# Attention kernel: weighted-value runs at the end of each section, runs of sums behind every second one

**Profile.** The page is one execution under the profiler, slowest core; times in us unless marked ns, Lnnn a source line. Parts: engine busy times, 40 slices in busy tenths (PEclk is TensorE's granted clock), DMA queues, the critical chain, the costliest instruction groups (busy, mean ns, idle before and its releaser), DMA issues. The chain is left out here.

```text
span 3563.3 us, 54833 instructions
## 1 busy us (share of the span) xinstructions
PE 3407.3 (96%) x19242; PEld 1385.6 (39%) x19242; DVE 2514.6 (71%) x4052; ACT 2145.6 (60%) x2523; POOL 1651.1 (46%) x808
## 2 busy tenths in 40 slices
PE   6999997999999999999999999979879999799999
PEld 3444443333333333333333333324434444344444
DVE  6777776777777777777777777737754454477775
ACT  3444442577777777777677777655645555566664
POOL 0000001588787887887887887876631111000000
PEclk9999998899999999999999999999989999899999
DMA  5454544232332332322323323128754544566553
GB/s 199 156 179 160 176 154 124 73 90 62 89 89 68 89 83 71 92 74 80 91 66 88 89 62 90 52 90 311 282 202 182 200 188 187 234 244 241 228 212 118
DMA packets 218566, 495.52 MB, mean 139 GB/s; under 512 B 46290, under 2 KB 79954, under 8 KB 191578
## 3 DMA queue, kind: packets, MB, share of 16 engines
q1 hardware_dynamic: 205328, 442.84, 37.2%
q10 hardware_dynamic: 13056, 50.33, 3.7%
HBM read 256.09 MB, written 186.67 MB: 124 GB/s over the span
## 5 line engine op out<-in xcount | busy, mean ns | idle before, releaser
L911 DVE TENSOR_REDUCE p_half_max<-p_scores 128x1 f32<-128x512 f32 x2048 | 1286.6, 684 | 364.5 <-PE p_scores L1037 349.6
L878 POOL TENSOR_TENSOR p_pair_sum<-p_probT 128x1024 f32<-128x1024 f32 x512 | 1205.4, 2362 | 342.9 <-ACT p_probT L1004 342.7
L1004 ACT ACTIVATE p_probT<-p_scoresT 128x1024 f32<-128x1024 f32 x1024 | 1007.2, 1022 | 321.9 <-PE p_scoresT L1059 215.5
L1037 PE MATMUL p_scores<-p_kq 96*128 96x512 f16 x2048 | 699.7, 387 | 10.2 <-DMA p_kq<-p_hi_lo 10.0
L1056 PE MATMUL p_scoresT<-p_kq 106*128 106x512 f16 x2048 | 640.7, 379 | 7.3 <-ACT p_probT L1004 7.2
L1065 PE MATMUL p_acc<-p_probT,p_v 128*32 128x512 f32 x4112 | 506.7, 599 | 0.0
L1037 PEld LDWEIGHTS p_scores<-p_kq 96*128 96x128 f16 x2048 | 190.4, 97 | 583.9 <-DVE p_half_max L911 339.1
L1518 PE MATMUL p_acc<-p_hi,all_win 128*128 128x512 f16 x1024 | 389.9, 381 | 12.5 <-POOL p_lo L1423 12.5
L1518 PE MATMUL p_acc<-p_lo,all_win 128*128 128x512 f16 x1024 | 389.7, 381 | 0.0
L1469 DVE TENSOR_REDUCE p_high<-p_g 128x1 f32<-128x2048 f32 x64 | 146.3, 2286 | 247.1 <-ACT p_g L1500 247.1
L1500 ACT ACTIVATE p_g<-p_acc,p_b_in,p_alpha 128x512 f32<-128x512 f32 x256 | 193.6, 776 | 174.4 <-PE p_acc L1518 174.3
(11 more groups left out here) (193 smaller groups left out, 4305.9 us busy)
## 6 DMA issues: line engine op xcount, KB each, us to landing
h_s<-p_g SPq DMA_DIRECT2D x64, 1024.0 KB, 3.9
p_h<-h_s SPq DMA_DIRECT2D x64, 1024.0 KB, 8.1
p_kq<-p_hi_lo SPq DMA_DIRECT2D x384, 128.0 KB, 2.4
p_x<-x SPq DMA_DIRECT2D x34, 1024.0 KB, 6.6
p_oT<-oT_s SPq DMA_DIRECT2D x36, 512.0 KB, 4.5
p_raw<-xnT_s SPq DMA_DIRECT2D x17, 1024.0 KB, 6.8
end_recip<-recip_s SPq DMA_DIRECT2D x65, 256.0 KB
p_ctx<-ctxT SPq DMA_DIRECT2D x16, 1024.0 KB, 6.9
```

The source lines that it names most:

```text
L878: pool.tensor_tensor(pair_sum[:, p, j:j + 2, :], probT[:, p % 2, j:j + 2, 0, :], probT[:, p % 2, j:j + 2, 1, :], ALU.add).then_inc(s_pre, 2)
L911: dve.tensor_reduce(half_max[:, par, j * 4 + n // 2, n % 2:n % 2 + 1], scores[:, u % 3, :], axis=AX.X, op=ALU.max, negate=True).then_inc(s ...
L1004: act.activation(probT[:, p % 2, j, :, :], scoresT[:, j % 2, :, :], ACT.Exp).then_inc(s_exp, 1)
L1037: pe.matmul(scores[:, u % 3, :], kq[par][0:QK, 1, j, (blk % 2 * 4 + qt) * P:(blk % 2 * 4 + qt + 1) * P], kq[par][0:QK, 0, j, half * CH:(ha ...
```

**Old kernel.**

| what | value |
|---|---|
| time, median of 3 | 3562.25 us |
| profiled execution: its own time, its span | 3565.28 us, 3563.3 us |
| busy in the span: TensorE, VectorE, ScalarE, GpSimd | 96%, 71%, 60%, 46% |
| busy in 1200 to 1400 us (200 us in attention): TensorE, VectorE, ScalarE, GpSimd | 199.93, 157.75, 144.00, 165.08 us |
| granted TensorE clock in that stretch | 1.00 |
| VectorE's reduction and reciprocal of the sums, in one block of the timeline | 1314.51 to 1314.97 us |
| ScalarE's exponential, 1024 of them | 1022 ns each |
| GpSimd's addition of a pair, 512 of them | 2362 ns each |

**Task.**

```python
qh = split_heads(q @ Wq + bq); kh = split_heads(k @ Wk + bk); vh = split_heads(v @ Wv + bv)
logits = einsum('bhqd,bhkd->bhqk', qh, kh) / sqrt(32)
tril = jnp.tril(jnp.ones((S, S)))
logits = logits + jnp.log(tril * 1e-09 + 1e-09)
attn = jax.nn.softmax(logits, axis=-1)
out = einsum('bhqk,bhkd->bhqd', attn, vh)
x = x + out_merged @ Wo + bo
x = x + ffn(layernorm(x))     # weights to 8 bits, activations to 16 bits
```

**Change tried.** The run of weighted values moves from the third to the fourth step in the first and third section, so that it is behind the fourth step in all sections. The sums move from behind the first step of the second and fourth section to directly behind that section's run of weighted values. `turn_maxima` stays behind the third step of the third section, but no longer stands within a run of weighted values. ScalarE's evacuations and the order of the banks follow.

```diff
@@ attend: place
-                if p % 2 == 1 and n == 1 and blk * 4 + p < BLOCKS * 4 + 2:
+                if p % 2 == 1 and n == 7 and blk * 4 + p < BLOCKS * 4 + 2:
                     place[blk, "sums", p // 2] = len(by_dve)
@@ scalar
-                        if step == 2:
+                        if step == 3:
                             evacuate_pv(blk)
-                        if p % 2 == 1 and j == 0:
+                        if p % 2 == 1 and j == 3:
                             evacuate_sums(blk, p // 2)
@@ tensor
-                        if p % 2 == 1 and j == 0:
-                            sums(blk, p // 2, blk * 16 + 8 * (p // 2) + 8)
-                        if j == (2 if p % 2 == 0 else 3):
+                        if p == 2 and j == 2 and blk + 1 < BLOCKS:
+                            turn_maxima(place[blk, "maxima"], blk + 1)
+                        if j == 3:
                             if p == 1:
                                 pe.wait_ge(s_raw, blk + 1)
                                 if blk % 2 == 0:
                                     pe.wait_ge(s_v[blk // 2 % 2], blk // 4 * 16 + 16)
                             pe.wait_ge(s_exp, blk * 16 + (p * 4 + 2))
                             pv(v_par, last_p, 0)
-                            if p == 2 and blk + 1 < BLOCKS:
-                                turn_maxima(place[blk, "maxima"], blk + 1)
                             pv(v_par, last_p, 1).then_inc(s_pv, 1)
+                            if p % 2 == 1:
+                                sums(blk, p // 2, blk * 16 + 8 * (p // 2) + 8)
```

**Predicted.** TensorE was taken as the bound, with VectorE's maxima a second limit behind it. Per two blocks, 1.84 us plus 0.74 us for reciprocals gave 2.58 us, +83 us over 32 pairs, 3645 us, shaded to 3635 us, range 3592 to 3660 us.

**After the run.** Change in run time: +2.0%.

| | us |
|---|---|
| before, median of 6 | 3563.66 (3560.02 to 3565.34) |
| changed, median of 6 | 3636.6 (3633.73 to 3640.2) |
| ratio | 1.0205, 95% interval 1.0193 to 1.0218 |
| profiled execution of the changed kernel: span | 3634.4 |

The change makes the kernel slower by 73 us. Nearly all of it lies in attention: VectorE takes its first maximum at 607.5 us and starts its last at 2333.8 us before, at 606.9 and 2404.3 us after, 71 us more.

A forecast was written before the change was run, and what follows sets the result against it.

The forecast's parts named there:

- the splitting of the maxima: Third section: two VectorE jobs of 0.28 us and a lone-matmul wait enter the burst, lengthening it 0.6 us, against 0.2 before.
- VectorE is the second limit: Attention's score tiles: VectorE's maxima at 0.62 us each and three banks make eight tiles take 4.04 us, against 3.75 unhindered.
- With the diagonal the wait: Sections with diagonal matmuls: TensorE's wait for VectorE's maxima is only about 0.1 us.
- TensorE's pace: Score bursts: TensorE makes two tiles and four matmuls in about 0.86 us.
- Joining two runs saves 0.23 us: Float32 runs, six a block becoming four: each joining saves 0.14 us of drain and 0.09 us of entry, twice a block.
- The reciprocals cost about 0.4 us a block: Fourth section: VectorE's reciprocals, 0.46 us together, fall into the burst and lengthen it about 0.4 us; 0.74 us per two blocks.
- ScalarE and GpSimd have slack: Over a block, neither engine was expected to limit the kernel; no cost was given.
- Sum: Two blocks: 1.84 us without reciprocals plus 0.74 us for them, 2.58 us; 32 pairs give +83 us, 3645 us.
- The shading: The summed 3645 us was lowered a little, to 3635 us, as some waits will overlap.
- The rival of the forecast: VectorE's waits hide behind TensorE's work; only joined runs count, 3549 us; chance of faster by over 0.2%: 0.09.

**Why the prediction was right.**

The forecast was 3635 us with a range of 3592 to 3660 us; measured were 3636.6 us. The main cause of the loss is that TensorE has to wait for VectorE's row maxima: the change gathers the float16 score tiles into bursts of eight between float32 runs, three score banks let TensorE get only three tiles ahead, and VectorE needs 0.62 us a tile. The number that shows it: with the maxima taken over half of each tile (0.42 us in place of 0.68 us for one), the change brought 11 us (3538.3 against 3549.6 us), while with whole maxima it cost 73 us (3636.6 against 3563.7 us). 84 us of the difference hang on the length of VectorE's maxima. One step of the account had the right size for a wrong reason: the splitting of the maxima, below.

Point by point:

- *VectorE is the second limit, and float32 runs are its time to catch up.* Borne out. Eight tiles without the diagonal were put at 4.04 us against 3.75 us unhindered; they took 3.99 us, and 3.68 us with halved maxima. With the diagonal the wait was put at 0.1 us; it is about 0.18 us (4.23 us against 4.05 us with halved maxima), so this term was too small. TensorE's pace was read loosely: the 0.86 us are a step of four matmuls in all, two of them score tiles, and not two tiles and four matmuls.
- *Joining two runs saves 0.23 us.* Keeping them apart, with halved maxima in both, cost 30.5 us over 128 joinings, 0.24 us each.
- *The splitting of the maxima (two small VectorE jobs on what a lone float32 matmul has turned), with its wait for the lone float32 matmul, moves into the burst and lengthens the third section by 0.6 us, against 0.2 us before.* The number holds, the reason does not. With the turn of the maxima and the splitting put back into the run of weighted values the kernel took 3610.3 us, 26 us less, which is the 0.4 us a block; and the third section of the changed kernel was 0.60 us longer than one of eight tiles alone (4.83 against 4.23 us). But the tiles behind the turn wait only for maxima that VectorE takes ahead of the splitting, which ends at 1310.71 us, 1.9 us before the next section's first tile. The 0.60 us are the lone matmul's own price (0.42 us with halved maxima) and about 0.18 us because it takes one of three banks in the burst. That a sum for the splitting gave the same 0.6 us was luck.
- *The reciprocals cost about 0.4 us a block.* Moved back into a float32 run by themselves they gave 22 us, 0.34 us a block (3614.7 us). Slightly over-sized.
- *ScalarE and GpSimd have slack.* ScalarE's waits for the sums rose from 130 to 315 us, but with halved maxima they were still 290 us and the kernel was faster than before the change. Idle time of ScalarE was a consequence.
- *Sum.* 3645 us by the terms, shaded to 3635 us. The 1.84 us for two blocks without the reciprocals do not come out of the terms as they are worded: four sections at 0.29 us, four at 0.1 us and two at 0.4 us, less four joinings at 0.23 us, are 1.44 us. The 0.4 us between them, 13 us over all blocks, have no stated source; without them the sum would be 3632 us. The shading was a judgement that waits overlap, and no run tested it; the unshaded sum is 8 us too high, against about 4 us of uncertainty in the measured difference. That the forecast came within 2 us is in part luck: the unsourced 13 us, the shading and the small errors of the terms cancel.

The split of the 73 us is then: 26 us for the turn outside the run (14 us of it TensorE's own time for a lone matmul, the rest waits for the maxima), 22 us for the reciprocals in the burst (42 us, not 48 us, for both at once: 3594.4 us with both put back), and 31 us for the rest. In that rest the joined runs save 30 us, so the bursts themselves cost some 61 us; this last figure is a difference, not a run. The start times give about as much: an estimate from 0.31 and 0.18 us of waiting in each section of eight tiles, four of either kind in two blocks, is 63 us; the little waiting that the kernel before already had would come off it.

The rival of the forecast, that the waits hide and only the joined runs count, gave 3549 us. It is what happens with halved maxima, where the change brings 11 us against the 13 us that this rival would give.

The Trainium skill gives a rule for the joined runs ("TensorEngine Tiling (Array Packing)", Key Properties): a change of the tiling mode drains TensorE. The float32 runs here use column tiles 32 wide and the score tiles do not, and each changeover pair costs 0.24 us, which agrees; no run separates the tiling from the change of data type.

**What to carry to other kernels.**

Between a fast producer and a slower consumer with a short ring of buffers, the producer's other work is the consumer's time to catch up: spread it evenly, even if each changeover costs something (here 0.24 us). To price a reordering, follow the consumer item by item from the start of a burst, with the ring's depth, and look which small jobs of the consumer used to fall into the gaps: here reciprocals of 0.46 us in a burst cost 22 us in all. Look also at what else takes a place in the ring: a lone matmul that took one of three banks in mid-burst cost 26 us with its changeovers. A small job costs nothing where no item that waits stands behind it, as the splitting of the maxima here. Average shares don't show this: VectorE was at 78% before and at 73% after, and it set the pace only within the bursts.

**What the runs showed of the hardware.**

TensorE's recorded busy time hides waits: in the kernel before it was busy for 999.57 us of 1000 us while its score weight loads waited for the maxima by 0.3 to 0.4 us at a time, and in the changed kernel with halved maxima it is at 1000.00 us and yet does 1% more matmuls (6661 against 6580). Count instructions in a stretch, or look at distances between starts. The Trainium skill warns of the same ("Perfetto Trace Analysis", Identifying the Most-Contended Engine): matmul busy share is no good measure of how near to its limit TensorE is. VectorE's reductions of a tile take 0.68 us each in the records but follow one another every 0.62 us; a forecast with 0.68 us would have made VectorE slower than it is.
